# A routed graph layer: lists of tokens by matmul into PSUM in place of scatters, next query features ahead of the attention's product, one tile's edge sums moved up

## The diff under test

Three parts. The scatters go: `places` splits a place in column (place / 128) and row, `listed` makes one-hot rows of both on VectorE (400 and 128 columns, float16), and `slot_list` multiplies them on TensorE (four matmuls of 400 columns per tile) into a list kept in PSUM bank 7, which is copied to SBUF once at the end. The query features of the next group are formed between the spreading of the denominators and the attention's product. The next group's first `aggregate` stands between the denominators and the gate.

```diff
 # TensorE
+            def slot_list(i, j):
+                pe.wait_ge(sem["slot_oh"], 12 * i + 6 * j + 6)
+                for k in range(2):
+                    for v in range(2):
+                        last = wmm(bank[7][:, 0:COLS], slot_p[:, k, v, :], slot_c[:, k, :], start=False, stop=False, skip_group_check=True)
+                last.then_inc(sem["slot_ps"], 1)
...
-            def group(i, prev, nxt):
-
+            def queries(i):
                 pe.wait_ge(sem["xt_in"], 16 * (i + 1))
                 if past(i):
                     pe.wait_ge(sem["h_sb"], 2 * i)
...
+            def group(i, prev, nxt):
+
                 def turn_mean(j):
                     pe.wait_ge(sem["mean_sb"], 2 * i + j + 1)
...
                 turn_mean(1)
+                if older:
+                    slot_list(prev - 1, 0)
                 of_mean(0)
                 if prev is not None:
                     turn_normalised(prev)
                 of_self(1)
+                if older:
+                    slot_list(prev - 1, 1)
                 of_mean(1)
...
                 last.then_inc(sem["den_ps"], 1)
+                if nxt is not None:
+                    aggregate(nxt, 0)
                 if prev is not None:
                     gate(prev)
...
                     last.then_inc(sem["spread_ps"], 1)
                 if nxt is not None:
-                    aggregate(nxt, 0)
+                    queries(nxt)
 # ScalarE (features_q: the relu and exp of the query features)
                 if later is not None:
                     onehots(later, 0)
                 if nxt is not None:
+                    features_q(nxt)
                     means(nxt, 0)
                 normalised(i)
 # VectorE (negative: scales the query features from PSUM, min with 0)
+            def listed(i, j):
...
+                for k in range(2):
+                    ts(slot_c[:, k, :], iota_c, posc[:, j, k:k + 1], None, ALU.is_equal).then_inc(sem["slot_oh"], 1)
+                    ts(slot_p[:, k, 0, :], iota_c[:, 0:128], posr[:, j, k:k + 1], own[0:T, :], ALU.is_equal, ALU.mult).then_inc(sem["slot_oh"], 1)
+                    ts(slot_p[:, k, 1, :], iota_c[:, 0:128], posr[:, j, k:k + 1], tile_row[0:T, j:j + 1], ALU.is_equal, ALU.mult).then_inc(sem["slot_oh"], 1)
...
                     stt(x2[:, j, :], bank[j][0:T, :], sv[0:T, S_ATT:S_ATT + 1], hh[:, j, :], ALU.mult, ALU.add).then_inc(sem["x2_sb"], 1)
                 if nxt is not None:
+                    negative(nxt)
                     means(nxt, 0)
 # GpSimd
-            def dispatch(i):
...
-                            out=slots, out_offset=bass.IndirectOffsetOnAxis(ap=posi[:, j, k:k + 1].bitcast(U32), axis=0),
 # SyncE
+                if nxt is not None:
+                    load_xt(nxt)
                 if later is not None:
                     edge_steps(later, 0)
                 if nxt is not None:
-                    load_xt(nxt)
                     load_x(nxt)
```

More of the change, by code:

```diff
@@ L30 @@
 CAP = -(-N // CH) * CH
+COLS = NE * CAP // 128
 MINS = -(-2 * N // CH)
@@ L57, in gps_layer_kernel @@
     ffd = nc.dram_tensor("ffd", [128, OVER * FFB], F16).ap()
-    slots = nc.dram_tensor("slots", [NE * CAP, 1], I32).ap()
     yd = nc.dram_tensor("yd", [MAXS * CH, D], F32).ap()
@@ L78, in gps_layer_kernel @@
             tn_sb tn_hi tn_lo tt_ps tt_sb gate_ps gate_dve gate_exp pos_ps
-            rows2_out x2t_out x2_out scat slots_out yd_zero disp_set pos_set x2_pad cnt_ps cnt_step sched2_set
+            rows2_out x2t_out x2_out slot_oh slot_ps idx_set yd_zero disp_set pos_set x2_pad cnt_ps cnt_step sched2_set
             b2_in ix_in g_in ix_taken rows_landed ct_ps ct_act ct_dve ch_ps c_gelu c_hi c_lo cp_ps y_sb y_st
@@ L95, in gps_layer_kernel @@
         Wg = sb("Wg", [128, 2, KC, NE], F16)
-        wgf = sb("wgf", [128, KC * NE], F32)
         b1 = sb("b1", [128, FC], F32)
@@ L150, in gps_layer_kernel @@
         posi = sb("posi", [T, 2, 2], I32)
-        tok = sb("tok", [T, 2], I32)
+        posc = sb("posc", [T, 2, 2], F32)
+        posr = sb("posr", [T, 2, 2], F32)
+        tok = sb("tok", [128, 2], I32)
+        own = sb("own", [128, 1], F32)
+        tile_row = sb("tile_row", [128, 2], F32)
+        counted = sb("counted", [T, 1], F32)
         eoff = sb("eoff", [128, NE], F32)
@@ L177, in gps_layer_kernel @@
         assert 2 * RING + SLOTS * T <= (OVER - 1) * FFB and (OVER - 1) * FFB + 2 * (KC * 8 + KC * 128 + GT) <= OVER * FFB - SLOTS // 2 * T
+        spare = 2 * RING + SLOTS * T + SLOTS * T % 2
+        iota_c = over[0:T, spare:spare + COLS]
+        slot_p = over[0:T, spare + COLS:spare + COLS + 4 * 128].rearrange("p (k v n) -> p k v n", k=2, v=2)
+        behind = (OVER - 1) * FFB + 2 * (KC * 8 + KC * 128 + GT)
+        slot_c = over[0:T, behind:behind + 2 * COLS].rearrange("p (k n) -> p k n", k=2)
+        assert spare + COLS + 4 * 128 <= (OVER - 1) * FFB and behind + 2 * COLS <= OVER * FFB - SLOTS // 2 * T
+        idx_all = ohs[:, 1200:1200 + 2 * COLS].bitcast(I32)
+        iota_n = ohs[:, 0:2 * COLS].bitcast(I32)
+        assert 2 * 6 * NT + 2 * 4 * 64 <= 1200 and 1200 + 2 * COLS <= SLOTS * T
         at = [0]
@@ L231, in gps_layer_kernel @@
         heads = carve(region2, KC * 8).rearrange("p (k h) -> p k h", k=KC)
+        wgf = carve(region2, KC * NE)
         all_ones = tri[0:8, :]
@@ L448, in _ @@
             for b in range(OVER):
-                sp.wait_ge(sem["agg_end"], NT if b == OVER - 1 else NT - 1)
-                if b == OVER - 1:
-                    sp.wait_ge(sem["spread_ps"], 2 * NG)
+                sp.wait_ge(sem["agg_end"], NT - 1)
+                if b == OVER - 2:
+                    break
                 part = slice(b * FFB, (b + 1) * FFB)
@@ L458, in _ @@
             sp.wait_ge(sem["agg_end"], NT)
+            sp.wait_ge(sem["spread_ps"], 2 * NG)
+            sp.wait_ge(sem["slot_ps"], 2 * NG)
+            part = slice((OVER - 2) * FFB, OVER * FFB)
+            sp.dma_start(over[:, part], ffd[:, part]).then_inc(sem["ff_back"], 16)
+            sp.wait_ge(sem["agg_end"], NT)
             sp.wait_ge(sem["sched2_set"], 1)
-            sp.wait_ge(sem["scat"], 64 * NG)
+            sp.wait_ge(sem["idx_set"], 1)
             for e in range(NE):
@@ L464, in _ @@
                 if e == 0:
-                    sp.dma_start(idx[:, 0:2], slots[0:CH, :].rearrange("(p c) o -> p (c o)", p=128)).then_inc(sem["ix_in"], 16)
+                    sp.dma_start(idx[:, 0:2], idx_all[:, 0:2]).then_inc(sem["ix_in"], 16)
                 with sp.Fori(lo if e else 1, hi) as r:
@@ L470, in _ @@
                     sp.wait_ge(sem["rows_landed"], landed)
-                    off = nc.s_assert_within((r - lo) * CH + e * CAP, e * CAP, (e + 1) * CAP - CH,
+                    off = nc.s_assert_within((r - lo) * 2 + e * (CAP // 128), e * (CAP // 128), (e + 1) * (CAP // 128) - 2,
                                               skip_runtime_bounds_check_because="an expert has tokens / CH steps, rounded up")
                     turn = nc.s_assert_within((r & 1) * 2, 0, 2, skip_runtime_bounds_check_because="r & 1 is 0 or 1")
-                    sp.dma_start(idx[:, bass.ds(turn, 2)], slots[bass.ds(off, CH), :].rearrange("(p c) o -> p (c o)", p=128)).then_inc(sem["ix_in"], 16)
+                    sp.dma_start(idx[:, bass.ds(turn, 2)], idx_all[:, bass.ds(off, 2)]).then_inc(sem["ix_in"], 16)
             for n in range(2):
@@ L480, in _ @@
                 turn = nc.s_assert_within((hi + n & 1) * 2, 0, 2, skip_runtime_bounds_check_because="r & 1 is 0 or 1")
-                sp.dma_start(idx[:, bass.ds(turn, 2)], slots[0:CH, :].rearrange("(p c) o -> p (c o)", p=128)).then_inc(sem["ix_in"], 16)
+                sp.dma_start(idx[:, bass.ds(turn, 2)], idx_all[:, 0:2]).then_inc(sem["ix_in"], 16)
             sp.wait_ge(sem["x2_out"], 16 * NG)
@@ L526, in _ @@
                                pattern=[[1, 128]], channel_multiplier=-1).then_inc(sem["ident_set"], 1)
-            pool.iota(tok[:], [[128, 2]], base=-G * 128, channel_multiplier=1).then_inc(sem["ident_set"], 1)
-            pool.wait_ge(sem["disp_set"], 1)
-            pool.dma_start(slots.rearrange("(p c) o -> p (c o)", p=128), no_nodes).then_inc(sem["slots_out"], 16)
+            pool.iota(tok[:], [[128, 2]], base=0, channel_multiplier=1).then_inc(sem["ident_set"], 1)
             def tabs(i, b):
@@ L583, in _ @@
             rows_b(NG - 2, 1, False)
+            pool.wait_ge(sem["yd_zero"], 16)
+            pool.iota(iota_n, [[1, COLS]], base=0, channel_multiplier=0).then_inc(sem["ident_set"], 1)
             for j in range(G):
@@ L606, in gathers @@
                         ).then_inc(pair("gathered_b")[j], 16)
-            def dispatch(i):
[L609 to L614, removed]
-                            out=slots, out_offset=bass.IndirectOffsetOnAxis(ap=posi[:, j, k:k + 1].bitcast(U32), axis=0),
-                            in_=tok[:, j:j + 1], in_offset=None,
-                        ).then_inc(sem["scat"], 16)
```

(86 more changed lines are left out.)

## The computation

```python
xn = layernorm(x)
x = x + gnn(xn, src, dst, deg) + linear_attention(xn)
t = layernorm(x)
probs = softmax(t @ gate_w.T + gate_b)
top_v, top_i = top_k(probs, 2)
cw = zeros_like(probs).at[arange(T)[:, None], top_i].add(top_v)
x = x + shared_experts(t) + einsum('etd,te->td', routed_experts(t), cw)

# linear attention, phi(t) = elu(t) + 1
out = (phi(q * SCALE) @ (phi(k).T @ v)) / (phi(q * SCALE) @ phi(k).sum(0) + 1e-8)
```

## The kernel as it stood

| what | before |
|---|---|
| time, median of 3 (lowest to highest) | 2406.87 us (2398.54 to 2411.47) |
| profiled execution, and its span | 2402.84 us, 2401.2 us |
| PE busy (share of the span) | 2160.7 us (90%) |
| DVE busy | 1449.1 us (60%) |
| ACT busy | 1089.0 us (45%) |
| POOL busy | 1410.8 us (59%) |
| mean granted TensorE clock | 0.933 |
| scatters to `slots` (POOL, L614) | 100, 122.5 us busy |

### Its profile

How to read it: one execution, slowest core, us unless ns; L and a number is a source line. 1 busy time by engine, 2 the same in 40 slices (tenths; PEclk the granted TensorE clock), 3 DMA queues, 4 the chain that set the end, 5 groups by cost and what they waited for, 6 DMA issues and landing times. The chain is left out here.

```text
span 2401.2 us, 46138 instructions
## 1 busy us (share of the span) xinstructions
PE 2160.7 (90%) x13181; PEld 1429.7 (60%) x13182; DVE 1449.1 (60%) x3330; ACT 1089.0 (45%) x2118; POOL 1410.8 (59%) x1470
## 2 busy tenths in 40 slices
PE   4988996999989999989999998997499999879998
PEld 2444554666656666656556665665366666657776
DVE  6887984556655666566556565565244444436666
ACT  3555675454544545445445454541244444323332
POOL 3665666777777777777777777672232223234442
PEclk8999998999989999989889998998699999989999
DMA  8647646787888888897888888876244454467775
GB/s 281 199 125 249 200 142 175 231 260 234 201 208 245 252 231 214 219 258 228 228 208 205 212 258 222 220 231 194 62 159 163 159 167 158 142 191 260 247 249 205
DMA packets 185855, 497.60 MB, mean 207 GB/s; under 512 B 45244, under 2 KB 58044, under 8 KB 183880
## 3 DMA queue, kind: packets, MB, share of 16 engines
q0 software_dynamic: 95984, 309.84, 44.1%
q1 hardware_dynamic: 66649, 135.52, 20.8%
q10 hardware_dynamic: 23167, 51.60, 5.5%
HBM read 373.97 MB, written 122.76 MB: 207 GB/s over the span
## 5 line engine op out<-in xcount | busy, mean ns | idle before, releaser
L652 POOL DMA_INDIRECT region<-table,idx x122 | 115.6, 948 | 302.2 <-PE bank L1282 265.4
L596 POOL DMA_INDIRECT region<-table,ebuf x225 | 222.2, 988 | 87.1 <-issue 87.1
L596 POOL DMA_INDIRECT Wff<-table,ebuf x225 | 219.8, 977 | 80.8 <-issue 79.8
L309 PE MATMUL bank<-Wff,region 128*125 128x512 f16 (+1 forms) x636 | 245.9, 387 | 13.9 <-DVE region L1962 6.8
L310 PE MATMUL bank<-Wff,region 128*125 128x512 f16 (+1 forms) x636 | 244.3, 384 | 0.0
L311 PE MATMUL bank<-Wff,region 128*125 128x512 f16 (+1 forms) x636 | 243.9, 384 | 0.0
L603 POOL DMA_INDIRECT Wff<-table,ebuf x200 | 207.1, 1035 | 60.9 <-issue 58.8
L1129 PE MATMUL bank<-Wff 128*125 128x512 f16 x850 | 233.0, 443 | 0.0
L603 POOL DMA_INDIRECT region<-table,ebuf x200 | 197.1, 985 | 61.0 <-issue 60.0
L807 ACT ACTIVATE Wff<-iota_f,ebuf 128x125 f16<-128x125 f32 x425 | 125.9, 386 | 182.9 <-DMA ebuf<-edges 171.9
L1129 PE MATMUL bank<-region,ohs 128*125 128x512 f16 x850 | 194.2, 387 | 11.0 <-DMA region<-table,ebuf 8.7
(11 more groups left out here) (309 smaller groups left out, 5583.6 us busy)
## 6 DMA issues: line engine op xcount, KB each, us to landing
yd<-region ACTq DMA_DIRECT2D x59, 512.0 KB, 3.0
x2d<-region SPq DMA_DIRECT2D x25, 512.0 KB
table<-region SPq DMA_DIRECT2D x25, 512.0 KB, 6.7
region<-x2d SPq DMA_DIRECT2D x25, 512.0 KB, 5.0
table<-region POOLq DMA_DIRECT2D x50, 250.0 KB, 3.4
xnt<-region POOLq DMA_DIRECT2D x25, 500.0 KB, 4.0
region<-xnt SPq DMA_DIRECT2D x25, 500.0 KB, 5.3
x2t<-region SPq DMA_DIRECT2D x25, 500.0 KB, 4.4
```

What stands on the lines that cost most here:

```text
L309: wmm(ps, xh, wh, start=first, stop=False)
L596: pool.indirect_dma_start(out=ring[j][:, s, :], out_offset=None, in_=table, in_offset=bass.IndirectOffsetOnAxis(ap=ebuf[j][:, 2 * s:2 * s ...
L652: pool.indirect_dma_start(out=tg[:, c, :], out_offset=None, in_=table2, in_offset=bass.IndirectOffsetOnAxis(ap=idx[:, 2 * turn + c:2 * tur ...
```

## On the chip

The edit cost 7.1% of the run time.

The changed kernel takes 2576.18 us (median of 10; 2571.65 to 2578.08), the kernel before 2403.77 us beside it: a ratio of 1.0715, 95% interval 1.0688 to 1.0743. That is slower by 172 us, beyond the forecast range.

The account below looks back on a forecast made before the run. TensorE was taken to set the group loop's pace: 50.9 - 3.4 + 1.4 + 7.5 = 56.4 us a group, 5.5 more, times 23 is 126 us. With -4 at the end, 2407 + 122 is 2529; forecast 2525 us, range 2460 to 2575.

Parts of the forecast that it names:

- the direction: Whole kernel: slower, chance 0.85; faster 0.10, within half a per cent 0.05.
- Idle time added: Group loop: TensorE idles about 7.5 us a group, its next first transpose waiting for ScalarE's copy of the mean.
- Idle time removed: Group loop: TensorE's waits for query features behind scatters, the next features' load and the reciprocal go, 3.4 us a group.
- The clock: Group loop: part of the next edge sums runs at half clock, roughly replacing the loss after today's waits.
- List matmuls: Group loop, TensorE: eight added list matmuls cost about 1.4 us a group.
- The number of groups and the end: Loop: 5.5 us more a group, times 23, is 126 us; turn to the experts: about -4 us.
- The strongest way to the other side: Group loop: VectorE's chain overlaps better, idle under 1 us, period 49 us, 2360 us in all; chance of faster 0.10.

## Afterwards

### Why the prediction had the direction and the wait right and came out too small

**The main cause.** The kernel took 2576.18 us against 2403.77, and the order of the engines' programs makes most of that. Before, the next group's first edge sums (7.5 us at full clock) ran on TensorE between the spreading and the attention's product, beside a stretch in which VectorE works nearly without a gap; and the queries behind the product covered the steps from it to the next features. After, the sums stand ahead of the spreading, where VectorE idles for it: 213.0 us of waiting in place of 48.0. The queries stand ahead of the product, so nothing covers what follows it on VectorE and ScalarE (x2, the negative part, relu, exp and the copy of the first mean): TensorE waits 165.2 us for that copy, in all 24 groups. With both moves and the scatters kept the kernel took 2532.7 us; with the lists and the old order 2365.75 us. So the lists save 37 us in the old order and cost 43 in the new one. On top of the lists the early sums alone made 2485.13 us, the early queries alone (sums behind the spreading) 2561.29 us, both 2576.18 us. (2532.7, 2485.13 and 2561.29 are single executions; the differences from 2365.75 and from before are 119 us and more.) The two costs don't add; that both lay bare the same chain through VectorE is the reading, not a separate test. With the copy of the mean moved ahead of relu and exp the kernel still took 2530.4 us and TensorE waited 147.8 us for the copy of the second mean, so ScalarE's order is only the nearest reason. In that variant VectorE's chain sets the period: leaving out 2.3 us a group of its root steps made 2466.75 us of 2530.4. In the changed kernel itself this was not tried.

**Idle time added** (forecast 7.5 us a group: about 22 us of chain against some 14 of TensorE's work). The mechanism and the size held. The chain from the start of the spreading to the end of the copy took 21.8 us in one group of the loop; in the whole loop TensorE's waits come to 180.0 us after (165.2 for the copy, 9.7, 4.6 and 0.5 for others), 7.5 us a group. The exact match is partly luck: the copy alone makes 6.9 us, waits that the forecast didn't name the rest, and in that one group TensorE filled 15.9 us, not 14, and idled 5.97. The Trainium skill, "PSUM — Partial Sum Buffer", section "Engine vs sequencer instructions", says that VectorE's, ScalarE's and GpSimd's queues are strictly first in, first out, and that matmuls run in program order; the trace agrees: the sums that the copy reads were complete at 1254.4 us, their reciprocal degrees, behind the negative part in VectorE's program, came at 1275.7, and the copy ran at 1276.9, behind relu and exp.

**Idle time removed** (forecast 3.4 us, from a window of eight groups). Over the whole loop TensorE's waits of before were 70.6 us, 2.9 a group. The window held three of the seven waits for the features, and made the saving some 10 us too large.

**The clock** (forecast: the half-clock time behind the new idle stretch roughly replaces the old one, so nothing in the sum). This step failed, and it is the largest of the missing terms: the loop's granted clock fell from 0.92 to 0.88. With 7.0 us as the cost of a group (168 us over 24) the difference of the terms is about 7.0 - 7.5 + 2.9 - 1.4 = 1.0 us a group. The kernel with both moves and the scatters, which has no list matmuls, bears it out: TensorE's busy time from first to last spreading rose from 1150.4 to 1165.8 us, although one set of edge sums (7.5 us) had left that stretch, which makes some 23 us. In one group the first 4.6 us of the queries ran at half clock behind gate and spreading, and so did 6.4 us from the first mean's transposes on, behind the idle stretch. By the rows of that group the slow queries only shortened the wait behind them, while the slow transposes and edge sums stand behind that wait and lengthen the group.

**List matmuls** (forecast 1.4 us a group). Right: in one group four of them start at 1292.62 and the next operation at 1293.31, so 0.69 us, twice a group.

**The number of groups and the end** (23 times 5.5, and -4 us). The move touches 24 groups, and a group costs 7.0 us, so 168 us in place of 126. From the last spreading to the first expert matmul it took 57.5 us after and 56.5 before, and the experts' matmuls took 395.8 us from first to last against 391.4. The end gave +6 us, not -4: making the last lists seems to take up what the scatters' waits gave back. These lines of the experts' first matmul (first and last start at their end) show both figures; the last spreading started at 1662.9 before and at 1830.8 after. Before:

```profile
L1293 PE MATMUL bank<-region,Wff x472: 272/273/421, 1719.4 to 2110.8; 128*128 128x256 f16 x158
```

After:

```profile
L1318 PE MATMUL bank<-region,Wff x472: 272/273/421, 1888.3 to 2284.1; 128*128 128x256 f16 x158
```

Together: 10 us for the saving, some 25 us for the clock, 5.5 us for the 24th group and 10 us for the end make the 51 us by which 122 fell short of 173. Why the experts' part is 4 us longer was not isolated. It goes with the lists more than with the order: from first to last matmul it took 395.3 us with the lists alone and 391.1 with the moves alone. With the lists its index loads come from SBUF and its stores go out in shorter rows.

**The strongest way to the other side** (VectorE's chain overlaps better, TensorE idles under 1 us a group, and the freed scatter waits bring 2360 us) did not come: TensorE idled 7.5 us. Its last part is true by itself: with the lists in the old order the kernel took 2365.75 us.

### What to carry to other kernels

Before a block of matmuls is moved to cover one wait, look at what the other engines do beside it where it stands. Here it covered 0.8 us of a reciprocal in its new place and had covered a VectorE stretch in its old one. Two engines of which neither is busy all the time (TensorE 87%, VectorE 59%) can still set a period together, by turns; the sum of one's gapless stretch and the other's uncovered work is the number to lower. And run the parts of a change apart, each against both orders: the lists by themselves made this kernel 1.7% faster, and under the moves, with a loss of 7% in all, they cost time.

### What was not expected of the hardware

Moving work lowered the clock of matmuls that were not touched themselves: the queries' 250-column matmuls took 278 ns in the mean before (384 of them, L1178) and 314 ns after (L1190). The small matmuls of gate and spreading now come right ahead of them and no longer ahead of edge sums. With the two moves and the scatters kept it was 317 ns, so the order does it and not the lists. The second edge sums rose from 383 to 451 ns behind the idle stretch, and the first fell from 446 to 380 ns, as they now follow full work. So in these traces the half-clock time is not tied to an operation; it falls on what stands behind the stretch of small matmuls or behind the idle one.
